# Picked rows by indirect DMA in place of one-hot gather matmuls

## What was changed

The picking rounds also ask for the index of each maximum. The indices, turned by TensorE, give a table of row numbers, and GpSimd issues six indirect DMAs a pass, each of 128 rows of 512 bytes (four of queries, two of keys in pairs of groups). TensorE turns the fetched rows in place of the gather matmuls. The one-hot rows for adding back come from a ramp over tokens compared with each picked token's number. Counts are worked out once, in the prologue. The scratch copy of the normalized rows is laid out by token. PLAN and FIRST are given new places; the way in which query and value chunks of the second layer are added, in two pairs, stays.

```diff
             def p_round(k):
                 rows = slice(0, 64 if k < ROUNDS_K else 32)
+                dve.wait_ge(p_top, 3 * k + 1)
                 dve.max(top8[rows], lgw[rows]).then_inc(p_top, 1)
+                dve.wait_ge(p_top, 3 * k + 2)
+                dve.max_index(slot[rows, 8 * k:8 * k + 8], top8[rows], lgw[rows]).then_inc(p_top, 1)
+                dve.wait_ge(p_top, 3 * k + 3)
                 dve.match_replace(lgw[rows], top8[rows], lgw[rows], PICKED).then_inc(p_top, 1)
...
             def p_picked():
-                dve.tensor_tensor_scan(cum, onesr, msk, 0.0, ALU.mult, ALU.add).then_inc(p_top, 1)
-                dve.wait_ge(p_top, n + 2)
-                dve.tensor_tensor(cum, cum, msk, ALU.mult).then_inc(p_pos, 1)
+                dve.tensor_copy(tok[0:32, :], slot[0:32, :])
+                dve.tensor_copy(tok[32:64, 0:NK], slot[32:64, 0:NK])
...
+            def l0_gath():
+                b = now[0]
+                if b == 0:
+                    gp.wait_ge(p_wr, 16 * B)
+                    gp.wait_ge(p_pos, 2)
+                else:
+                    gp.wait_ge(*RB.filled("gk", 1))
+                for g in range(G + G // 2):
+                    rows = row_q[:, b, g:g + 1] if g < G else row_k[:, b, g - G:g - G + 1]
+                    gp.indirect_dma_start(xg[:, g, :], None, xn_d[:, :], bass.IndirectOffsetOnAxis(ap=rows, axis=0))\
+                      .then_inc(ld_xg, 16)
...
-            def gather(n, u, w):
-                bk = open_(RB, u)
-                pe.wait_ge(sel_ready, at(sel_ready) + n)
-                for t in range(NT):
-                    mm = pe.matmul(bk[:, 0:G * w], xn[:, t, :], sel[:, t * G * w:(t + 1) * G * w],
-                                   start=(t == 0), stop=(t == NT - 1))
-                mm.then_inc(r_fill, 1)
-
             def l0_gq():
-                pe.wait_ge(ld_xn, at(ld_xn) + 16)
-                gather(2, "gq", NQ)
+                bk = open_(RB, "gq")
+                pe.wait_ge(ld_xg, at(ld_xg) + 16 * (G + G // 2))
+                for g in range(G):
+                    mm = pe.transpose(bk[:, g * NQ:(g + 1) * NQ], xg[:, g, :], ident[:, :])
+                mm.then_inc(r_fill, 1)
             def l0_gk():
-                gather(3, "gk", NK)
+                bk = open_(RB, "gk")
+                for g in range(G // 2):
+                    mm = pe.transpose(bk[:, g * P:(g + 1) * P], xg[:, G + g, :], ident[:, :])
+                mm.then_inc(r_fill, 1)
...
-            def selection(k, w, tiles):
-                n = tiles.stop - tiles.start
-                dve.tensor_tensor(sel[:, 0:NT * G * w].rearrange("p (t g j) -> p t g j", t=NT, g=G)[:, tiles],
-                                  iota1[:, 0:w].unsqueeze(1).unsqueeze(1).broadcast_to((P, n, G, w)),
-                                  posT[:, tiles, k, :].unsqueeze(3).broadcast_to((P, n, G, w)), ALU.is_equal)\
-                   .then_inc(sel_ready, 1)
...
             def l0_selT():
-                dve.wait_ge(ld_pos, at(ld_pos) + 16)
-                dve.tensor_scalar(selT[:, :, :], selT[:, :, :], iotac[:, 0:1], None, ALU.is_equal).then_inc(selT_ready, 1)
+                for g in range(G):
+                    last = dve.tensor_scalar(selT[:, g, :], iota[:, :], at_q[:, now[0], g:g + 1], None, ALU.is_equal)
+                last.then_inc(selT_ready, 1)
```

More of the change, by code:

```diff
@@ L7 @@
 I32 = mybir.dt.int32
+U32 = mybir.dt.uint32
 ALU = mybir.AluOpType
@@ L49 @@
 PLAN = {
-    "SP": ((-127, "load"), (0, "loadx vre wsum.0 wsum.1 wsum.3 kwe")),
-    "ACT": ((-4, "tanh lerp"), (1, "vre lerp2 kwe ge gqe gke smalle"), (15, "axe.0 axe.1"), (45, "axe.2"),
[6 rows of a table removed]
+    "SP": ((0, "vre loadx kwe wsum.0 wsum.1"),),
+    "ACT": ((-4, "tanh"), (1, "lerp vre lerp2 kwe ge"), (12, "gqe"), (15, "gke"), (27, "smalle"),
+        (30, "axe.0 axe.1"), (45, "axe.2"), (64, "axe.3"), (72, "exp"), (77, "ptne pte.0"), (80, "oe.0"),
+        (83, "pte.1"), (87, "oe.1"), (90, "pte.2"), (94, "oe.2 pte.3"), (97, "yTe"), (100, "oe.3"),
+        (111, "xTe gates")),
[4 rows of a table added]
         (72, "wsum.0"), (74, "wsum.1"), (77, "ptn"), (78, "pt.0"), (79, "vw.0"), (81, "o.0"), (83, "pt.1"),
         (84, "vw.1"), (89, "o.1 wsum.2"), (90, "wsum.3"), (91, "pt.2"), (92, "vw.2"), (94, "o.2"), (95, "pt.3"),
[7 rows of a table removed]
[6 rows of a table added]
 }
@@ L155, in l0_slots @@
 def l0_slots():
-    early = [(-0.2, ("load",)), (-0.1, ("dd",)), (0.9, ("tanh",)), (1.0, ("lerp",)), (1.1, ("vr",)), (1.2, ("vre",))]
-    a = [[("lerp2",)], [("kw",)], [("kwe",)], [("g",)], [("ge",)], [("selq", 0)], [("selq", 1)], [("gq",)], [("gqe",)],
+    early = [(-0.1, ("dd",)), (0.9, ("tanh",)), (1.0, ("lerp",)), (1.1, ("vr",)), (1.2, ("vre",))]
+    a = [[("lerp2",)], [("kw",)], [("kwe",)], [("g",)], [("ge",)], [("gath",)], [("gq",)], [("gqe",)],
          [("gk",)], [("gke",)], [("small",)], [("smalle",), ("ax", 0)]]
@@ L290, in layers @@
         ident = sb("ident", [P, P])
-        iota1 = sb("iota1", [P, P])
-        iotac = sb("iotac", [P, 1])
+        iota = sb("iota", [P, T])
+        at_q = sb("at_q", [P, B, G])
+        row_q = sb("row_q", [P, B, G], U32)
+        row_k = sb("row_k", [P, B, G // 2], U32)
+        base_q = sb("base_q", [P, B, G])
         ddw_s = sb("ddw_s", [P, D])
@@ L316, in layers @@
         xr = sb("xr", [P, NT, D])
-        xn = sb("xn", [P, NT, D])
+        xg = sb("xg", [P, G + G // 2, D])
         xTp = sb("xTp", [P, T + 1])
@@ L349, in layers @@
         wa = sb("wa", [P, NT * AH])
[L350 to L353, removed]
+        cnt = sb("cnt", [P, B, NT])
+        rcnt = sb("rcnt", [P, B, NT])
+        nz = sb("nz", [P, B, NT])
         x1 = sb("x1", [P, NT, D])
@@ L406, in layers @@
         p_fill = ssem("p_fill"); p_act = ssem("p_act"); p_dve = ssem("p_dve")
-        p_top = ssem("p_top"); p_pos = ssem("p_pos"); p_posT = ssem("p_posT"); p_zero = ssem("p_zero")
+        p_top = ssem("p_top"); p_pos = ssem("p_pos"); p_posT = ssem("p_posT"); p_cnt = ssem("p_cnt"); p_zero = ssem("p_zero")
         p_blk = ssem("p_blk"); p_log_ = ssem("p_log"); p_st = ssem("p_st"); p_ldk = ssem("p_ldk"); p_ldv = ssem("p_ldv")
         p_ld2 = ssem("p_ld2"); p_ldm = ssem("p_ldm")
-        ld_x = ssem("ld_x", 16); ld_xn = ssem("ld_xn", 16); next_xT = ssem("next_xT", 16)
-        ld_posT = ssem("ld_posT", 16); ld_pos = ssem("ld_pos", 16)
+        ld_x = ssem("ld_x", 16); ld_xg = ssem("ld_xg", 16 * (G + G // 2)); next_xT = ssem("next_xT", 16)
         dif_ready = ssem("dif_ready", 1); th_done = ssem("th_done", 1); e_done = ssem("e_done", 1)
@@ L421, in layers @@
         ot_done = ssem("ot_done", NPAIR)
-        sel_ready = ssem("sel_ready", 3); selT_ready = ssem("selT_ready", 1)
+        selT_ready = ssem("selT_ready", 1)
         smt_done = ssem("smt_done", 1); sig_ready = ssem("sig_ready", 1)
@@ L425, in layers @@
         gn = ssem("gn", 5 + NEWTON); sq_done = ssem("sq_done", 1); gnp = ssem("gnp", 2); y_ready = ssem("y_ready", 1)
-        cnt_s = ssem("cnt_s", 5); base_s = ssem("base_s", 2); x0_new = ssem("x0_new", 1); x1_new = ssem("x1_new", 1)
+        base_s = ssem("base_s", 2); x0_new = ssem("x0_new", 1); x1_new = ssem("x1_new", 1)
         wins_ready = ssem("wins_ready", 1); ln_s = ssem("ln_s", 4 + NEWTON)
@@ L520, in layers @@
         wr_pad = beat[:, 0:B * 64].rearrange("p (b n) -> p b n", b=B)
-        lgw, msk, onesr = (pt[0:64, k, :, :].rearrange("p a b -> p (a b)") for k in range(3))
-        cum = oo[0:64, 0, :]
+        lgw, msk = (pt[0:64, k, :, :].rearrange("p a b -> p (a b)") for k in range(2))
+        slot = pt[0:64, 2, 0, :].bitcast(U32)
+        tok = oo[0:64, 0, 0:NQ]
         top8 = hmax[0:64, 0:8]
-        posTb = x1[:, :, :].rearrange("p a b -> p (a b)")[:, 0:B * NT * 2 * G].rearrange("p (b t k g) -> p b t k g", b=B, t=NT, k=2)
         winT_s = x2T[:, 0:P]
@@ L588, in p_st_ @@
                 sp.wait_ge(p_xn, NT * (b + 1))
-                sp.dma_start(xn_d[b], src[:, k * T:(k + 1) * T]).then_inc(p_wr, 16)
+                sp.dma_start(xn_d[b * T:(b + 1) * T].rearrange("(t p) d -> p t d", p=P),
+                             src[:, k * T:(k + 1) * T].rearrange("p (t d) -> p t d", t=NT)).then_inc(p_wr, 16)
                 sp.wait_ge(p_act, PB.was_read(f"xT{b}")[1])
@@ L662, in l1_store @@
                 sp.dma_start(out[now[0]].rearrange("(t p) d -> p t d", p=P), x1[:, :, :]).then_inc(out_sent, 16)
-            st = {("l0", "load"): l0_load, ("l0", "loadx"): l0_loadx, ("l0", "vre"): l0_vre, ("l0", "kwe"): l0_kwe,
+            st = {("l0", "loadx"): l0_loadx, ("l0", "vre"): l0_vre, ("l0", "kwe"): l0_kwe,
                   ("l0", "wsum"): l0_wsum, ("l1", "store"): l1_store}
-            run({**st, ("p", "st"): p_st_, ("p", "xn0"): p_xn0, ("p", "picked"): p_picked}, first_stages("SP"))
+            run({**st, ("p", "st"): p_st_, ("p", "xn0"): p_xn0}, first_stages("SP"))
             run(st, body_stages("SP"))
@@ L677, in _ @@
```

(97 more changed lines are left out.)

35 lines of the change are left out of this document (3 added, 32 removed), and 41 rows, old and new, of tables (FIRST, PLAN).

## What the kernel has to compute

```python
q_top, q_idx = jax.lax.top_k(q_logits, NQ)        # NQ = 128, NK = 64, g = 4
queries = x[bidx, q_idx]
kv_top, kv_idx = jax.lax.top_k(kv_logits, NK)
key_values = x[bidx, kv_idx]
...                                                # attention per group
summed = jnp.zeros_like(x).at[b2, flat_idx].add(flat_o)
counts = jnp.zeros((b, n), x.dtype).at[b2, flat_idx].add(1.0)[..., None]
meaned = summed / jnp.clip(counts, 1e-05)
return jnp.where(counts > 0, meaned, null_token)
```

## Baseline

| | |
|---|---|
| median of three runs (lowest, highest) | 1538.88 us (1538.28, 1540.51) |
| profiled execution's own time | 1540.44 us |
| span of its trace | 1538.6 us |
| TensorE matmul busy | 1424.1 us (93%) |
| VectorE busy | 1193.0 us (78%) |
| GpSimd busy | 778.4 us (51%) |
| ScalarE busy | 555.7 us (36%) |
| chain that ended last | TensorE 76%, VectorE 15%, ScalarE 4% |

### One profiled run, no edit

One profiled execution on the slowest core, in us unless ns is written; L12 is line 12 of the kernel. 1 busy time (PEld: TensorE's weight loads), 2 busy tenths in 40 slices (PEclk: granted clock), 3 DMA queues, 4 the chain that ended last, 5 costly groups with the idle time before them and its releaser, 6 DMA issues.

```text
span 1538.6 us, 24271 instructions
## 1 busy us (share of the span) xinstructions
PE 1424.1 (93%) x9052; PEld 939.6 (61%) x9052; DVE 1193.0 (78%) x2068; ACT 555.7 (36%) x1230; POOL 778.4 (51%) x543
## 2 busy tenths in 40 slices
PE   4699899989999899999999899999999899998987
PEld 1587356665577456775577556774567555774465
DVE  7955787887778888787878888788878878878743
ACT  2311215631175214542165313642165312650164
POOL 1333465635755365636665365636655457543622
PEclk9699999999999999999999999999999999999999
DMA  9530202102021301202021300303021110200000
GB/s 318 186 90 1 76 1 55 43 22 62 1 56 43 82 1 28 71 8 76 1 56 43 82 1 1 97 1 82 1 56 42 51 32 1 72 19 7 0 1 8
DMA packets 35783, 72.12 MB, mean 47 GB/s; under 512 B 5858, under 2 KB 19379, under 8 KB 34003
## 3 DMA queue, kind: packets, MB, share of 16 engines
q1 hardware_dynamic: 33056, 61.93, 14.4%
q10 hardware_dynamic: 2610, 8.63, 1.5%
HBM read 59.60 MB, written 10.94 MB: 46 GB/s over the span
## 4 chain that ended last, share of the span: by engine, by line
PE 76%; DVE 15%; ACT 4%; issue 3%; POOL 1%; ACTq 1%; DMA 0%; SPq 0%; DVEq 0%; POOLq 0%
PE bank L1251 25%; PE bank L1289 8%; PE bank L1297 7%; PE bank L1312 7%; PE bank L1138 4%; DVE yg L1777 3%; PE bank L1265 3%; PE bank L1106 3%; PE bank L1083 2%; DVE vb L1512 2%; PE bank L1209 2%; PE bank L1189 2%; PE bank L1145 2%; PE bank L1200 2%; DVE nmax L1755 1%
## 5 line engine op out<-in xcount | busy, mean ns | idle before, releaser
L1251 PE MATMUL bank<-wqkv_s,x2T 128*128 128x512 f32 x960 | 454.0, 600 | 2.9 <-DVE yg L1735 2.9
L1735 DVE TENSOR_TENSOR yg<-bank,sg 128x512 f32<-128x512 f32 x336 | 225.0, 685 | 85.9 <-PE bank L1251 55.4
L1251 PEld LDWEIGHTS bank<-wqkv_s,x2T 128*128 128x128 f32 x960 | 172.2, 193 | 159.1 <-issue 142.8
L1755 DVE TENSOR_REDUCE nmax<-bank 128x1 f32<-128x512 f32 x256 | 169.4, 678 | 93.0 <-PE bank L1289 93.0
L969 ACT ACTIVATE pr<-bank,nmax 128x512 f32<-128x512 f32 x256 | 176.2, 688 | 84.1 <-DVE nmax L1755 82.5
L777 POOL TENSOR_TENSOR vv<-vv,yg 128x512 f32<-128x512 f32 x88 | 117.4, 1334 | 152.3 <-DVE yg L1735 142.9
L860 ACT ACTIVATE pt<-bank 128x512 f32<-128x512 f32 x256 | 153.1, 598 | 113.2 <-PE bank L1297 111.3
L1297 PE MATMUL bank<-ident,pr 128*128 128x128 f32 x1024 | 165.9, 285 | 5.3 <-ACT pr L969 3.7
L1297 PEld LDWEIGHTS bank<-ident,pr 128*128 128x128 f32 x1024 | 109.3, 141 | 76.0 <-issue 55.0
L1289 PE MATMUL bank<-kT,qT 64*128 64x256 f32 x1024 | 145.9, 403 | 5.5 <-ACT pr L969 3.0
L705 POOL TENSOR_TENSOR lp<-lp,aa 128x512 f32<-128x512 f32 x40 | 51.6, 1308 | 189.4 <-ACT lp L869 189.4
(11 more groups left out here) (256 smaller groups left out, 2331.9 us busy)
## 6 DMA issues: line engine op xcount, KB each, us to landing
vb<-v_scratch SPq DMA_DIRECT2D x32, 512.0 KB, 4.8
rb<-r_scratch SPq DMA_DIRECT2D x32, 512.0 KB, 6.7
rb<-pos_scratch SPq DMA_DIRECT2D x8, 1024.0 KB, 4.7
wqkv_s<-in_wqkv_dram ACTq DMA_DIRECT2D x1, 3840.0 KB, 13.9
xn<-xn_scratch SPq DMA_DIRECT2D x8, 256.0 KB, 5.3
xr<-in_x_dram SPq DMA_DIRECT2D x8, 256.0 KB, 2.9
v_scratch<-vb SPq DMA_DIRECT2D x8, 256.0 KB, 2.7
r_scratch<-rb SPq DMA_DIRECT2D x8, 256.0 KB, 2.0
```

The source lines that it names most:

```text
L1251: pe.matmul(bk[:, :], x2T[:, t * P:(t + 1) * P], wqkv_s[:, kind, e, :], start=True, stop=True)\
L1735: dve.tensor_tensor(gated(c).rearrange("p (h d) -> p h d", h=H), YB.bank(f"y{c}")[:, :].rearrange("p (h d) -> p h d", h=H), g5[:, t, 1 if ...
L1755: dve.tensor_reduce(nmax[:, a:a + 1], YB.bank(f"s{a}")[:, :], X, ALU.max, negate=True)\
```

## A guess before measuring

TensorE was taken to bound the kernel, 95.6% busy from 400 to 1400 us. 1538.9 - 26 (TensorE) - 3 (VectorE) + 4 (first pass) gave 1514, plus 2 us for orders that fit less well: 1516 us, range 1503 to 1532.

## Measured

Run time went down by 0.75%.

The changed kernel takes 1527.45 us (median of four runs, 1526.17 to 1529.09); the kernel before took 1538.73 us (1538.28 to 1540.51). The ratio is 0.9925, with a 95% interval of 0.9912 to 0.9939: 11.3 us less. The profiled execution took a span of 1524.3 us. It was the fastest of its four, and that of before the slowest of its four, so the two traces differ by 14.3 us, 3 us more than the medians.

What follows compares the result with a forecast made beforehand.

Steps and rivals of the forecast that it cites:

- the terms for them: Seven steady passes: 26 us less by TensorE, 3 less by VectorE, 2 back for orders that fit less well.
- TensorE bounds the steady passes: Stream from 400 to 1400 us: TensorE 95.6% busy, so a microsecond off it is nearly one off the end.
- The net of gathers and turns: TensorE, each pass: gathers of 5.6 us go, six turns of 1.9 us come; net 3.7 us, 26 in seven.
- VectorE's relief: VectorE loses 4.5 us a pass of building one-hot rows and some counts; 2 to 6 us come back in all.
- Six fetches: GpSimd in the stream: indirect fetches of 1 to 1.5 us each, 6 to 9 us of queue a pass, mostly hidden.
- The rival by which each fetch would hold GpSimd 3 us: Fetches of 3 us or more make TensorE wait 6 us a pass, first pass 15 us later: 1570 us; slower 0.09.
- The first pass was put at 2 to 5 us later: Ahead of the stream: index searches add 11 us, tokens come some 7 us later, folds fill the wait; costs 2 to 5 us once.

## Review

### Why the prediction held in its range and missed in two of its terms

The forecast was 1516 us, range 1503 to 1532; measured 1527.45 us. The direction and the range held, and half of the gain did not come. Two terms were missed in opposite directions, and that they partly cancelled is luck: the steady passes gained 30.8 us where the terms for them give 27, and the first pass lost 16.7 us where 4 were put in. (These lengths are from single traces, which differ by 3 us more than the medians do.)

**The main cause of the outcome: TensorE does less in each of the seven steady passes, and about half of that gain is handed back by the index searches ahead of the first batch's fetches.** From the end of the first batch's first layer to the end of the last batch's, the time fell from 1229.4 to 1198.6 us, by 30.8 us; up to the end of the first batch's first layer it rose from 143.5 to 160.2 us, by 16.7 us. With the sixteen index searches alone left out, the changed kernel took 1510.96 us in place of 1527.45 us, and the first batch's first layer ended 13.6 us earlier.

**TensorE bounds the steady passes, and what is taken off it comes off the time.** Right. TensorE is busy 95.5% of that stretch before and 95.1% after. With the gather matmuls put back into the changed kernel, the stretch grew by 34.5 us; with each gather of the kernel before cut to a quarter, 27 us of work, it shrank by 19.2 us, and 5.7 us went into new waits for VectorE's one-hot rows.

**The net of gathers and turns was put at 3.7 us a pass, 26 us in seven.** Too small. The turns were priced as 0.31 us each from a group of 128 that was read as 64; in the changed kernel six of them take 1.0 us a pass, not 1.9. So 4.6 us a pass went, 32 us in seven.

**VectorE's relief was put at 2 to 6 us, from 4.5 us a pass of compares gone.** The term counted only what goes. The one-hot rows for adding back, now four compares in place of one, take 20.8 us in the steady passes where they took 10.1, and so VectorE's busy time there fell by 22.3 us, 3.2 us a pass. And the picture of a sum of independent shares was too simple. With the building of the one-hot rows for the gathers left out of the kernel before, and all else kept, the steady passes took 2.5 us less, and the whole kernel no less (ratio 1.0005, 0.9993 to 1.0016). But with TensorE's gathers cut as well, 8.2 us more went than with the cut alone. And with the same compares put back into the changed kernel, the time rose to 1554 us, by 27 us, whether in one piece (25 us of compares) or spread over three places (31 us), so by about all that they take: TensorE then waited eight times, 2 to 3 us each, for an addition on GpSimd that came late behind VectorE, and ran at times at 1.2 GHz behind the wait. VectorE was no bound before, and after the change it has little room left.

**Six fetches, priced at 6 to 9 us of GpSimd's queue, mostly hidden.** Right. From the first to the next arithmetic of GpSimd they take 7.2 us in a steady pass (504.3 to 511.5 us), 0.94 us each with 0.30 us between them, and stand in a gap. No wait of TensorE for the fetched rows shows in the trace. The rival by which each fetch would hold GpSimd 3 us did not happen. The Trainium skill, DMA: Bandwidth & Descriptors, section Issuing engine by pattern, names GpSimd as the engine that issues indirect transfers; the trace shows them all on its queue.

**The first pass was put at 2 to 5 us later. This is the step that failed: it came 16.7 us later.** The forecast had the picked token numbers 7 us later, the turned rows at 90 to 92 us where the second gather had ended at 88.4 us, the folds (products of weights on TensorE) filling the wait, and nothing behind the turns. (By its own prices, tokens at 76 us, 6 to 9 us for the fetches and 2 us to land, the rows would have been there at 84 to 87 us; it put them at 88 to 90.) Three parts:

- The logits were copied at 42.3 us, not 37.9 us. Since traces of kernels with the same prologue had them at 37.9 to 41.8 us, and putting the coarse store of the normalized rows back gave 40.05 us, only about 2 of these 4.4 us seem to belong to the change, to its finer store; the rest looks like an early trace of before.
- From the copy of the logits to the last row in turned form it took 57.3 us in place of 50.5 us, 6.8 us more. The searches add 0.78 us to each round, 12.5 us where 11 were forecast; some small copies among the rounds took 1.6 us more; 3.6 us came back from the prefix sum and the product, as forecast. So the picked tokens came 10.6 us later, and 3.8 us were won behind them. The searches are a serial chain on one engine, and no work of TensorE can shorten it: TensorE stood idle for 18.3 us until 83.4 us. The folds did fill the wait for the fetches, which moved their last data before 96.0 us, while the folds ended at 96.1 us; 24 spare turns, 2.8 us, stand between them and the first turn of a fetched row. Without the searches the first layer of the first batch ended 13.6 us earlier with the logits at the same 42.3 us.
- Behind the turns another 5.5 us were lost, on the way to the addition that ends the first layer. There the one-hot rows for adding back are built by four operations in place of one, 4.7 us in place of 1.3 us, in front of the evictions; TensorE waits 2.2 us for one of them and then runs at 1.2 GHz (granted clock 0.50 from 144.6 to 149.3 us). This was read from the two traces and not tried alone.

The wait for the picked table, in the changed kernel's waits of TensorE (us, times, longest):

```profile
PE bank L1056 <- DVE pt L1420: 18.3, 1, 18.3
```

### What to carry to other kernels

A change that makes each steady pass cheaper by work done once up front is two changes; cut the span at a landmark of each pass and price the serial chain of the first pass by itself; work that another engine does meanwhile hides that engine's work, not the chain. Where two engines are both over 80% busy, the gain of relieving them is not a sum: taken off alone, the second engine's work was worth next to nothing here; with the first engine relieved, 8 us of its 30; and put back into the changed kernel, about all that it takes. So price both together, and look at what a wait does to TensorE's clock. When a price is taken from a group of instructions, check the count against the loop in the source.

### What the runs showed of the hardware

An index search on VectorE costs the same as a maximum: 0.68 us for 512 elements a partition, and 0.08 us for loading the values. On 32 partitions it takes no less than on 64.

One compare of 128x2048 with a scalar for each partition took 1.28 us in the first pass of before, while the GpSimd product beside it took 2.24 us, against 1.27 us for the next ones. Cut into four of 128x512, the same work took 4.71 us beside three GpSimd products, which then took 1.44, 1.34 and 1.32 us; the shortest of the 32 such compares in the trace took 0.47 us. The two timelines, before first (start, us, what):

```profile
126.08 1.28 DVE L1504 TENSOR_SCALAR rb<-rb,iotac 128x2048 f32<-128x2048 f32 x1
...
126.24 2.24 POOL L748 TENSOR_TENSOR th<-th,gnw_s 128x512 f32<-128x512 f32 x1 [4.89 <-DVE th L1596]
```

```profile
136.65 4.71 DVE L1471 TENSOR_SCALAR rb<-iota,at_q 128x512 f32<-128x512 f32 x4
...
136.81 1.44 POOL L735 TENSOR_TENSOR th<-th,gnw_s 128x512 f32<-128x512 f32 x1 [4.89 <-DVE th L1564]
138.33 1.34 POOL L737 TENSOR_TENSOR th<-th,gnb_s 128x512 f32<-128x512 f32 x1
139.75 1.32 POOL L740 TENSOR_TENSOR th<-th,dif 128x512 f32<-128x512 f32 x1
```

The four compares stand back to back, 0.48, 1.50, 1.50 and 1.48 us, and the last three end at 138.54, 139.96 and 141.36 us, each 0.29 us behind the end of a product (138.25, 139.67 and 141.07 us). So the two engines seem to take turns, one whole instruction each. The Trainium skill, SBUF — State Buffer, section SBUF: two separate sides, says that VectorE and GpSimd share one pair of ports under an exclusive lock, which whichever starts first holds for its whole instruction; on VectorE's side it counts an instruction in a 2-port perf mode, or one with two inputs in SBUF while GpSimd reads SBUF. The times here agree, though no run tried the cut alone: each piece can lose its turn anew.
